# Moving the cell output into the layer-0 attention, taking moments a batch ahead, and splitting the first stack loads

### Which function is being tuned?

```python
xn = _layernorm(x, axis=-1)
x = x + _L0_attn_ref(xn, ...) + _L0_ffn_ref(xn, ...)
# _L0_attn_ref: softmax(causal(q k^T / sqrt(8))) v, then  wv @ W_o.T + b_o
# _L0_ffn_ref:  c scanned over the 16 batches; h = tanh(xn @ wo.T + c_final @ uo.T + bo)
xn = _layernorm(x, axis=-1)
x = x + _L1_attn_ref(xn, ...) + _L1_ffn_ref(xn, ...)
```

### What was edited?

The cell's contribution `c_final @ uo.T` (CU) is computed at the end of the first block, in the PSUM of the values. In the attention block GpSimd adds CU to HX and the bias to X, ScalarE takes the tanh between two exponentials, and GpSimd adds it to X: once per batch, at units 7, 12, 10 and 18 of the batch's 24. The middle block loses these passes; its VectorE takes the moments of batch b+1 before it normalises batch b, with two buffers for them, and TensorE's output runs two batches ahead in three PSUM buffers. The stack loads of the first two batches, formerly in one lump after batch 4, are issued in four portions after batches 6 to 9.

```diff
 # first block, SyncE
-                    if b == 4:
+                    if 6 <= b < 10:
+                        s, half = (b - 6) // 2, (b - 6) % 2
                         sp.wait_ge(stack_clear, 1)
-                        for s in range(2):
-                            sp.wait_ge(parts_stored[s], 64)
-                            for half in range(2):
-                                load_stacks(sp, s, s, half)
+                        sp.wait_ge(parts_stored[s], 64)
+                        load_stacks(sp, s, s, half)
 # first block, VectorE, then TensorE, at the end
+                dve.wait_ge(cu_ps, 1)
+                nc.vector.tensor_copy(CU, psVH[:, :, 0:D])
...
+                for t in range(NST):
+                    ins = nc.tensor.matmul(psVH[:, t, 0:D], C2[:, t * P:(t + 1) * P], uo_h[:, :], start=True, stop=True)
+                ins.then_inc(cu_ps, 1)
 # attention, GpSimd, after the mask of unit v
+                    if v % BU == 7:
+                        nc.gpsimd.tensor_tensor(HX[:, v // BU], HX[:, v // BU], CU, ALU.add).then_inc(h_pre, 1)
+                    if v % BU == 12:
+                        nc.gpsimd.tensor_tensor(X[:, v // BU], X[:, v // BU],
+                                                ab_row[:, :].unsqueeze(1).to_broadcast([P, NST, D]), ALU.add).then_inc(x_bias, 1)
+                    if v % BU == 18:
+                        pool.wait_ge(h_tanh, v // BU + 1)
+                        pool.wait_ge(x_bias, v // BU + 1)
+                        nc.gpsimd.tensor_tensor(X[:, v // BU], X[:, v // BU], HX[:, v // BU], ALU.add).then_inc(x_h, 1)
 # attention, ScalarE, after the exponentials of unit v
+                    if v % BU == 10:
+                        act.wait_ge(h_pre, n + 1)
+                        nc.scalar.activation(HX[:, n], HX[:, n], ACT.Tanh).then_inc(h_tanh, 1)
 # middle block, TensorE
-                    if n >= 2:
-                        pe.wait_ge(x1_ready, n - 1)
+                    if n >= 3:
+                        pe.wait_ge(x1_ready, n - 2)
...
                 output(0)
+                output(1)
                 for b in range(B):
-                    if b + 1 < B:
-                        output(b + 1)
+                    if b + 2 < B:
+                        output(b + 2)
 # middle block, VectorE (L780, L787, L789 and the layer norm of before go)
+                def moments(b):
+                    k = b % 2
+                    dve.wait_ge(y_ps, b + 1)
+                    nc.vector.tensor_tensor(X[:, b], psB[:, b % 3], X[:, b], ALU.add).then_inc(x1_ready, 1)
...
+                    nc.vector.tensor_scalar(var1[:, k, :], mv1[:, k, :, 1], EPS, None, ALU.add).then_inc(var_ready, 1)
+                def normal(b):
+                    k = b % 2
+                    dve.wait_ge(rstd_ready, B + b + 1)
+                    for t in range(4):
+                        ins = nc.vector.tensor_scalar(HX[:, b, t, :], X[:, b, t, :], mv1[:, k, t, 0:1], rstd1[:, k, t:t + 1],
+                                                      ALU.subtract, ALU.mult)
+                    ins.then_inc(xs_ready, 1)
+                moments(0)
                 for b in range(B):
                     if b + 1 < B:
-                        tanh_argument(b + 1)
...
+                        moments(b + 1)
+                    normal(b)
```

More of the change, by code:

```diff
@@ L85, in linker @@
     return link, at, lambda: state["n"]
[L88 to L101, removed]
 def program(nc, a, out):
@@ L128, in program @@
         uo_h = sb(ctx, "uo_h", [P, D])
-        stats = sb(ctx, "stats", [P, 4, 6])
-        mv = sb(ctx, "mv", [P, 4, 2])
         rstd = sb(ctx, "rstd", [P, 3, 4])
@@ L195, in program @@
             "qk_sb", "vh_out", "gates_ready", "c_ready", "second_ready", "parts_ready"))
-        exponent = sem("exponent")
+        exponent, cu_ps = sem("exponent"), sem("cu_ps")
+        CU = C2[:, :].rearrange("p (n d) -> p n d", n=NST)
         a_dve, res_ready = sem("a_dve"), sem("res_ready")
@@ L200, in program @@
         qk_in = [[sem(f"qk_in{s}{half}") for half in range(2)] for s in range(2)]
-        def power(eng, n):
-            eng.wait_ge(var_ready, n + 1)
-            nc.gpsimd.tensor_tensor(rstd[:, 1, :], rstd[:, 0, :], rstd[:, 2, :], ALU.pow).then_inc(rstd_ready, 1)
         NWA = 5
@@ L435, in _ @@
                         values_h(b + 1)
+                pe.wait_ge(c_ready, B + 1)
+                pe.wait_ge(vh_out, B)
+                for t in range(NST):
+                    ins = nc.tensor.matmul(psVH[:, t, 0:D], C2[:, t * P:(t + 1) * P], uo_h[:, :], start=True, stop=True)
+                ins.then_inc(cu_ps, 1)
         pa.close()
@@ L456, in program @@
         st_done, exp_done, masked, pv_done = sem("st_done"), sem("exp_done"), sem("masked"), sem("pv_done")
+        ab_row = sb(pb, "ab_row", [P, D])
+        ab_in, h_pre, h_tanh, x_bias, x_h = (sem(n) for n in ("ab_in", "h_pre", "h_tanh", "x_bias", "x_h"))
         o_evac, scaled, turned, wc_in = sem("o_evac"), sem("scaled"), sem("turned"), sem("wc_in")
@@ L477, in _ @@
             def _(sp):
+                sp.dma_start(ab_row[:, :], a["attn_bo"].to_broadcast([P, D])).then_inc(ab_in, 16)
                 for h in range(HG):
@@ L523, in _ @@
                 spread_values(1)
+                pool.wait_ge(ab_in, 16)
                 for v in range(NALL):
@@ L659, in program @@
         rw = sb(pc, "rw", [P, NE])
-        ab_row = sb(pc, "ab_row", [P, D])
-        CU = C2[:, :].rearrange("p (n d) -> p n d", n=NST)
         QT1, KT1, VT1 = (BIG[:, n, :].rearrange("p (b s) -> p b s", b=B) for n in range(3))
@@ L664, in program @@
         WP, bias1 = sb(pc, "WP", [P, 3, D]), sb(pc, "bias1", [P, 4])
[L665 to L668, removed]
+        stats1, mv1 = sb(pc, "stats1", [P, 2, 4, 6]), sb(pc, "mv1", [P, 2, 4, 2])
+        var1, rstd1 = sb(pc, "var1", [P, 2, 4]), sb(pc, "rstd1", [P, 2, 4])
+        c_in = sem("c_in")
+        y_ps, x1_ready, xs_ready, xT_ps, xT_sb = (sem(n) for n in ("y_ps", "x1_ready", "xs_ready", "xT_ps", "xT_sb"))
+        r_ps, log_sb, c_dve = sem("r_ps"), sem("log_sb"), sem("c_dve")
         qkv_ps, qkv_sb, bias1_ready = sem("qkv_ps"), sem("qkv_sb"), sem("bias1_ready")
         psA2 = ps(pc, "psA2", [P, 4, D])
-        psB = ps(pc, "psB", [P, 2, 4, D])
+        psB = ps(pc, "psB", [P, 3, 4, D])
         psR = ps(pc, "psR", [P, S])[:, 0:4 * NE]
-        psCU = ps(pc, "psCU", [P, NST, D])
         psP3 = ps(pc, "psP3", [P, 3, S])
@@ L682, in _ @@
                 sp.dma_start(rw[:, :], a["router"]).then_inc(c_in, 16)
-                sp.dma_start(ab_row[:, :], a["attn_bo"].to_broadcast([P, D])).then_inc(c_in, 16)
                 sp.dma_start(WP[:, :, :], a["in_proj"].rearrange("p (n d) -> p n d", n=3)).then_inc(c_in, 16)
@@ L689, in _ @@
             def _(pool):
[L690 to L695, removed]
                 for b in range(B):
-                    if b + 1 < B:
-                        add_bias(b + 1)
-                    power(pool, b + B)
+                    pool.wait_ge(var_ready, B + b + 1)
+                    nc.gpsimd.tensor_tensor(rstd1[:, b % 2, :], var1[:, b % 2, :], rstd[:, 2, :], ALU.pow).then_inc(rstd_ready, 1)
             @block.tensor
             def _(pe):
[L703 to L706, removed]
+                pe.wait_ge(c_in, 16 * 4)
                 def output(n):
-                    if n >= 2:
-                        pe.wait_ge(x1_ready, n - 1)
+                    if n >= 3:
+                        pe.wait_ge(x1_ready, n - 2)
                     for t in range(4):
-                        ins = nc.tensor.matmul(psB[:, n % 2, t, :], OT_all[:, n, t * P:(t + 1) * P], WC[:, :],
+                        ins = nc.tensor.matmul(psB[:, n % 3, t, :], OT_all[:, n, t * P:(t + 1) * P], WC[:, :],
                                                start=True, stop=True)
@@ L744, in _ @@
             def _(act):
-                act.wait_ge(c_in, 16 * 5)
+                act.wait_ge(c_in, 16 * 4)
                 nc.scalar.mul(bias1[:, 3:4], bias1[:, 0:1], SCALE).then_inc(bias1_ready, 1)
                 act.wait_ge(bias1_ready, 1)
-                def tanh(n):
-                    act.wait_ge(hs_pre, n + 1)
-                    nc.scalar.activation(HX[:, n], HX[:, n], ACT.Tanh).then_inc(hs_ready, 1)
                 def of_xt(n):
@@ L759, in of_xt @@
                         nc.scalar.activation(dst[:, n, :], psP3[:, k, :], ACT.Identity, **args).then_inc(qkv_sb, 1)
-                tanh(0)
                 for b in range(B):
-                    if b + 1 < B:
-                        tanh(b + 1)
                     act.wait_ge(xT_ps, b + 1)
@@ L774, in _ @@
                 link, at, count = linker(dve, c_dve)
[L775 to L781, removed]
+                def moments(b):
+                    k = b % 2
+                    dve.wait_ge(y_ps, b + 1)
+                    nc.vector.tensor_tensor(X[:, b], psB[:, b % 3], X[:, b], ALU.add).then_inc(x1_ready, 1)
```

(13 more changed lines are left out.)

### What did one profiled run look like?

One profiled execution on the slowest core, in us unless ns is written; L12 is line 12 of the kernel. 1 busy time (PEld: TensorE's weight loads), 2 busy tenths in 40 slices (PEclk: granted clock), 3 DMA queues, 4 the chain that ended last, 5 costly groups with the idle time before them and its releaser, 6 DMA issues. The chain is left out here.

```text
span 1660.2 us, 27939 instructions
## 1 busy us (share of the span) xinstructions
PE 1254.7 (76%) x9697; PEld 578.3 (35%) x9698; DVE 1199.6 (72%) x1918; ACT 641.7 (39%) x1378; POOL 678.6 (41%) x875
## 2 busy tenths in 40 slices
PE   5959789899988999858846744689699948888700
PEld 3525333333333333335511100123233326666500
DVE  5737589999999999757759999889877714444311
ACT  4626357777777777724421021001000013444300
POOL 4636434444444444433217700168466510000076
PEclk9979879999999999978867567789799979999955
DMA  3444322121122112000001100000000031111133
GB/s 86 112 126 112 111 102 56 45 61 57 46 57 56 46 59 58 5 7 1 1 11 51 48 1 0 0 0 0 0 1 0 0 117 45 47 44 47 34 98 103
DMA packets 78910, 76.92 MB, mean 46 GB/s; under 512 B 15692, under 2 KB 70348, under 8 KB 78668
## 3 DMA queue, kind: packets, MB, share of 16 engines
q1 hardware_dynamic: 74699, 67.01, 14.1%
q0 software_dynamic: 4096, 8.40, 1.7%
HBM read 44.43 MB, written 30.41 MB: 45 GB/s over the span
## 5 line engine op out<-in xcount | busy, mean ns | idle before, releaser
L618 ACT ACTIVATE BIG<-psST 128x512 f32<-128x512 f32 (+1 forms) x768 | 361.8, 523 | 158.4 <-PE psST L579 145.8
L637 DVE TENSOR_REDUCE NM<-psS 128x2 f32<-128x1024 f32 (+3 forms) x512 | 385.9, 804 | 25.8 <-PE psS L565 25.8
L529 POOL TENSOR_SCALAR_AFFINE_SELECT BIG<-BIG 128x256 f32<-128x256 f32 x512 | 201.9, 406 | 277.3 <-ACT BIG L618 277.0
L882 POOL TENSOR_TENSOR BIG<-BIG 128x2048 f32<-128x2048 f32 x32 | 172.4, 5387 | 206.5 <-DVE BIG L1040 206.5
L1040 DVE SCALAR_TENSOR_TENSOR BIG<-BIG,relv,psA 128x1024 f32<-128x1024 f32 (+1 forms) x144 | 160.3, 1159 | 49.3 <-PE psA L1101 47.9
L592 PE MATMUL psO<-BIG 128*32 128x512 f32 (+3 forms) x2048 | 178.5, 443 | 0.3 <-POOL BIG L529 0.2
L556 PE MATMUL psS<-BIG 48*128 48x512 bf16 (+3 forms) x1024 | 151.2, 310 | 34.4 <-DVE NM L637 21.2
L1310 POOL DMA_INDIRECT HX<-sorted_y,pos x64 | 60.5, 946 | 261.0 <-DMA sorted_y<-BIG 241.8
L579 PE MATMUL psST<-BIG 50*128 50x512 bf16 (+3 forms) x1024 | 136.1, 303 | 32.7 <-ACT BIG L618 8.4
L1111 PE MATMUL psY<-BIG,WC 128*128 128x512 f32 x256 | 134.1, 651 | 4.6 <-ACT BIG L917 3.2
L1220 DVE SCALAR_TENSOR_TENSOR BIG<-BIG,psGU 128x352 f32<-128x352 f32 x72 | 37.5, 521 | 133.2 <-ACT BIG L1251 133.2
(11 more groups left out here) (159 smaller groups left out, 2059.1 us busy)
## 6 DMA issues: line engine op xcount, KB each, us to landing
q_stack<-BIG SPq DMA_DIRECT2D x32, 192.0 KB, 2.7
k_stack<-BIG SPq DMA_DIRECT2D x32, 192.0 KB, 3.0
BIG<-q_stack SPq DMA_DIRECT2D x64, 96.0 KB
BIG<-k_stack SPq DMA_DIRECT2D x64, 96.0 KB
sorted_x<-BIG SPq DMA_DIRECT2D x8, 576.0 KB, 5.5
BIG<-sorted_x SPq DMA_DIRECT2D x72, 64.0 KB, 1.8
sorted_y<-BIG SPq DMA_DIRECT2D x72, 64.0 KB, 1.6
X<-in_x SPq DMA_DIRECT2D x16, 256.0 KB, 3.5
```

The source lines that it names most:

```text
L529: ins = nc.gpsimd.affine_select(block_of, block_of, [[0, 2], [1, P]], ALU.is_ge, 0.0, base=0, channel_multiplier=-1)
L618: nc.scalar.activation(PR[:, v % PRING, ab, 0:w], psST[:, (2 * v + ab) % 3, 0:w], ACT.Exp)\
L637: ins = nc.vector.tensor_reduce(NM[:, u // GU % 2, :, hp, qb], psS[:, 2 * (u % 2):2 * (u % 2) + 2, c0:c0 + (qb + 1) * P], AX.X, ALU.max, n ...
L882: nc.gpsimd.tensor_tensor(PV[:, k % 3, 0], PV[:, k % 3, 0], PV[:, k % 3, 1], ALU.add).then_inc(pv_added, 1)
```

### How long did it take before?

| what | us |
|---|---|
| busy over the span: TensorE, VectorE, ScalarE, GpSimd | 1254.7, 1199.6, 641.7, 678.6 |
| first stage: start of the stores (L246) of batches 3, 4, 5, 6, 7, 8 | 62.89, 71.92, 99.84, 113.98, 121.73, 129.89 |
| first stage: the same of the last batch | 191.96 |
| first stage: one portion of stack loads (L219), issue of q then k | 3.76 to 4.00, then 2.12 to 2.17 |
| first stage: last step of the cell (L359) ends; last store issued; next block starts | 192.48; 194.69; 197.39 |
| middle stage: first and last L787 (the sum with the attention's output) | 724.7, 828.5 |
| middle stage, VectorE per batch: L780, L787, L789, L92, L95, L97, L100 | 0.69, 0.68, 0.69, 0.87, 0.38, 0.17, 2.05 |
| middle stage, TensorE per batch at full clock: L712, L737, L721, L727 | 1.05, 0.66, 0.96, 2.82 |
| middle stage: GpSimd's bias L693 and power L205, ScalarE's tanh L751 | 1.26, 1.02, 0.62 |
| middle stage: granted TensorE clock, 724.7 to 750 and 750 to 828.5 | 0.73, 0.87 |

### What was predicted before the run?

The prediction took the DMA queue to bound the first stage, VectorE then TensorE the middle, and VectorE (93% busy) to be busiest in attention. 1661 - 20 (first) - 22 (middle) + 3 (attention) gave about 1622 us, range 1609 to 1638.

### Did it help?

Change in run time: -3.1%.

The changed kernel takes 1610.05 us in the median of four runs (1604.42 to 1616.49), the kernel before 1661.05 in the same comparison; the ratio is 0.9688, 95% interval 0.9647 to 0.9729. The profiled execution took 1608.34 us, its span is 1606.5. The changed kernel's runs lie 12 us apart, so a few microseconds between variants are read from traces, by stage, not from totals.

| stage, us | before | after | difference |
|---|---|---|---|
| first block, to the attention's first instruction | 197.39 | 179.96 | -17.4 |
| attention, to the middle block's first DMA (router's weights) | 518.6 | 520.7 | +2.1 |
| middle block, to the next block's first DMA (`ones`) | 126.4 | 88.2 | -38.2 |
| the rest | 817.8 | 817.6 | -0.2 |

A forecast was written before the change was run, and what follows sets the result against it.

The forecast's parts named there:

- the right bound before and after: Middle block: VectorE sets the batch at 6.87 us before; TensorE bounds it after, at about 4.85 us back to back.
- the sum behind it: Middle block: sixteen batches save 22 to 32 us, the start about 2.4; 22 us taken off in all.
- The fear: Middle block: at the low clock, as at its start, TensorE needs over 9 us a batch, eating some of the saving.
- The 5.5 us of printed times: Middle block: TensorE's four groups in one batch, summed by their printed times; about 4.85 us back to back at high clock.
- about 4.4 us: Middle block: VectorE's need per batch once two adds of 0.69 us leave and the 1.13 us wait is covered.
- 20 us for the lump of 48 loads: First block: the lump of stack loads after batch 4 costs about 22 us; 20 us taken off.
- nearly hidden: First block: a portion's 6.2 us of issuing plus 3.3 of other issues, together 9.5 against a period of 8.9.
- the new product and copy for the cell hide: End of the first block: the 2 us of matmul and copy are hidden behind its last stores.
- 3 us for the work put into it: Attention: GpSimd and ScalarE have room, but TensorE waits in order for exponentials, so part reaches VectorE; 3 us added.
- The rival: Attention: the inserted 4.4 us per batch stall exponentials and masks in full, 70 us, about 1689 us; slower had chance 0.02.
- the middle block's term: Middle block: 22 us taken off the kernel's time.
- the first block's: First block: 20 us taken off the kernel's time for the lump of stack loads.

### Why was the prediction right, and where it was too small?

**The main cause.** 38.2 of the 53.7 us of the span come from the middle block, where a batch took 6.87 us on VectorE and now takes 4.80 us on TensorE. The block went from 126.4 us to 88.2 in the two traces. VectorE's batch had four parts that could go: two adds of 0.69 us, 1.13 us of waiting for the power on GpSimd, and 0.95 us in which its first normalising instruction was held up by GpSimd's bias pass. The change removes all of them, and 2.07 us would have been enough to meet TensorE.

**The parts don't add up.** With only the bias pass moved out, the block was 14.7 us shorter; with only the order changed, 27.2; with all passes moved but the order left, 34.5; with both, 38.2. Order and moved passes alone make 61.7 together, but each by itself brings VectorE to TensorE's 4.8 us or below it, and then the other has only the start of the block to win. TensorE's clock is part of that start: with only the order changed it was 0.50 to 0.53 from 728 to 740 us, and TensorE's second batch took 7.87 us. In the whole kernel's time the order makes no difference that shows once the passes are moved: 1609.0 us without it, 1610.1 with it.

**What the prediction had for the middle block.** It named the right bound before and after: VectorE at 6.87 us, then TensorE at "about 4.85 us back to back" (measured 4.80). The step that missed is the sum behind it: 22 to 32 us for the batches and 2.4 for the start, of which 22 were taken in all, for fear that the low clock would eat the rest. Measured were 38.2. The fear was a term of the wrong size. The granted clock was 0.84 over the whole block before. After, it was 0.50 from 704 to 710 us, while TensorE made the first three outputs in 5.49 us without a gap, and 1.00 from 711 us on; the first transposes start at 711.80, so no batch's transposes, logits or products ran at the low clock. Where that clock came back, in the changed kernel with the moments not taken ahead, it cost 3.4 us in one batch. The 5.5 us of printed times was no price either, since neighbouring groups overlap in the listing; 16 times 6.87 less 4.80 is 33 us, and TensorE's first transposes start 3.9 us earlier in the block (11.1 us after its first DMA, and 15.0 before), which makes 37 of the 38.2.

**The normalising's own time.** The prediction kept 2.05 us for it after the change and so had VectorE at "about 4.4 us". It takes 1.11, and VectorE's own batch is 3.14 us at the start of the block, where nothing holds it. This was in the trace of before: of the 64 normalising instructions the median took 336 ns and the longest 1290. The Trainium skill, "SBUF — State Buffer", section "SBUF: two separate sides", states that GpSimd and those VectorE operations that use two ports or have two SBUF inputs share a port pair under an exclusive lock, held for the whole instruction, and that the one that comes later is blocked. For the bias pass the traces agree: with it out of the block the longest normalising instruction fell to 348 ns. For GpSimd's power over 128x4 they don't: in the changed kernel it ran 1.03 us beside the normalising, whose instructions took at most 348 ns there too. The miss changed nothing in the sum, as TensorE bounds at 4.80 either way.

**The first block.** The prediction took 20 us for the lump of 48 loads; the block ended 17.4 us earlier, and with the lump put back the kernel took 1625.3 us, 15 us more, and its first block again ended at 197.9 us. The mechanism held: in the kernel before VectorE waited 24.2 us for a load of X that stood in the queue behind the lump. That one portion of loads a batch would be "nearly hidden" was a little too good: a portion takes about 6.3 us of issuing and the batch's other issues about 3.3, more than a batch, so the loads of X came late for four batches (10.2 us of waits on VectorE), and batches ran at 10.3 to 10.8 us there instead of 9.0. That the new product and copy for the cell hide at the end of the block held: the next block starts 2.7 us after the last store is issued, before and after.

**The attention.** The prediction added 3 us for the work put into it. In the two traces the stage is 518.6 us before and 520.7 after, but it is also 516.7 and 517.1 us with the same work in it (the changed kernel with the lump put back, and with the moments not taken ahead), and 516.9 with none of it (only the order changed), so no price of it can be told from the spread. VectorE was busy 452.6 us of the same 485 in both. The rival, that the 4.4 us a batch would stall masks and exponentials and cost 70 us, fell. A tanh between exponentials could have cost ScalarE more than its own time. The Trainium skill, "ScalarE: Activation LUTs", section "Table sets: the hidden batching unit", lists exp and tanh in one set, so that no table is loaded between them. The trace agrees: it has one table load, 1.28 us, at the start of the kernel, and the tanh takes 0.63 us.

In all: 20 + 22 - 3 = 39 us were forecast, and 17.4 + 38.2 - 2.1 + 0.2 = 53.7 measured in the two spans (the medians lie 51.0 apart). The direction and the mechanisms of the first and the middle block held; the 3 us for the attention can't be told. The time of 1610 us lies at the lower end of the range of 1609 to 1638, since the middle block's term was 16 us too small and the first block's 2.6 too large.

### What carries over to other kernels?

When several things lengthen the engine that bounds a stage, work out the next engine's back-to-back time first: here the new order alone and the moved passes alone each reached it, so each looks larger alone (27.2 and 34.5 us) than what it adds to the other (3.7 and 11.0). Look at the longest, not only the mean, of an instruction in a group: about one in four of up to 1.29 us among 0.34 points to something that holds it, and here it was a pass on GpSimd that looked free because GpSimd was mostly idle. On one DMA queue, a lump of issues holds up whatever stands behind it: here one load of X behind the lump cost VectorE 24.2 us of waiting, and the same loads in four portions cost 10.2.

### What did the hardware show beyond that?

A GpSimd pass of 1.26 us over 128x512 didn't run side by side with VectorE's normalising, nor with an add of two operands in SBUF: the later one was held, VectorE for 0.95 us in the kernel before, both a little (1.65 and 1.04 us instead of 1.26 and 0.69) with the order changed alone. An add with one operand in PSUM, inside the same pass, took its usual 0.68 us. GpSimd's power over 128x4 held up nothing: it ran beside the normalising in the changed kernel, 1.03 us against 1.02 before, and the normalising instructions took at most 348 ns. What of the two GpSimd operations makes the difference wasn't tried.
